# The bias of the first QKV product as a TensorE product, drained by ScalarE, and the LoRA product moved to the front

**Profiler page.** The page is one execution under the profiler, slowest core; times in us unless marked ns, Lnnn a source line. Parts: engine busy times, 40 slices in busy tenths (PEclk is TensorE's granted clock), DMA queues, the critical chain, the costliest instruction groups (busy, mean ns, idle before and its releaser), DMA issues.

```text
span 225.9 us, 4025 instructions; the slowest of 8 cores (223.4 to 225.9 us)
## 1 busy us (share of the span) xinstructions
PE 212.6 (94%) x1374; PEld 153.8 (68%) x1374; DVE 159.5 (71%) x482; ACT 140.8 (62%) x299; POOL 71.2 (32%) x88
## 2 busy tenths in 40 slices
PE   6499989999999999999999999999999999798993
PEld 5379767876667556567669659998875665454881
DVE  1298976999979899599544645777889996234551
ACT  2462687678747586796936791397396869475140
POOL 3914618209062200266341612253220007111020
PEclk9799999999999999999999999999999999999998
DMA  5897003000500020023161000000000000100011
GB/s 128 245 225 230 3 3 96 3 1 1 192 6 3 0 74 0 0 73 99 44 176 37 25 0 3 0 0 4 1 1 6 0 1 0 51 0 1 3 44 49
DMA packets 7252, 10.32 MB, mean 46 GB/s; under 512 B 2144, under 2 KB 3760, under 8 KB 7232
## 3 DMA queue, kind: packets, MB, share of 16 engines
q1 hardware_dynamic: 7232, 10.06, 15.5%
HBM read 8.91 MB, written 0.52 MB: 42 GB/s over the span
## 4 chain that ended last, share of the span: by engine, by line
PE 77%; DVE 7%; DMA 6%; ACT 4%; SPq 2%; issue 2%; POOL 0%; DVEq 0%; ACTq 0%
PE scores L896 12%; PE ctx_ps L915 11%; PE work L795 10%; PE work L865 9%; PE work L812 9%; PE work L818 8%; PE work L814 8%; PE scores L901 4%; DMA probs<-in_w 4%; DVE work L1110 3%; DMA QT<-minus_max 2%; PE work L997 1%; ACT QT L609 1%; PE work L998 1%; SPq L444 1%
## 5 line engine op out<-in xcount | busy, mean ns | idle before, releaser
L687 ACT ACTIVATE probs<-scores 128x512 f32<-128x512 f32 (+1 forms) x128 | 66.2, 571 | 24.1 <-PE scores L896 12.7
L896 PE MATMUL scores<-QT,KT 128*128 128x512 f32 (+1 forms) x128 | 46.2, 428 | 1.2 <-DMA QT<-minus_max 1.2
L865 PE MATMUL work<-KT,QT 128*128 128x384 f32 (+11 forms) x144 | 42.2, 380 | 0.9 <-ACT KT L666 0.6
L1110 DVE CUSTOM_DVE_ANT_0 work<-work,seen_sb 128x288 f32<-128x288 f32 (+7 forms) x64 | 34.7, 609 | 2.9 <-PE work L865 2.7
L865 PEld LDWEIGHTS work<-KT,QT 128*128 128x128 f32 x144 | 25.5, 190 | 8.4 <-DVE rowmax L1110 2.0
L915 PE MATMUL ctx_ps<-probs,V 128*32 128x512 f32 (+1 forms) x256 | 29.9, 573 | 0.0
L525 POOL TENSOR_TENSOR rstd<-veps,neghalf 128x1 f32<-128x1 f32 x14 | 7.8, 558 | 65.7 <-DVE veps L1035 65.7
L896 PEld LDWEIGHTS scores<-QT,KT 128*128 128x128 f32 x128 | 23.5, 190 | 7.0 <-DMA QT<-minus_max 2.1
L544 POOL TENSOR_TENSOR rot<-qk,sin_sb 128x160 f32<-128x160 f32 (+1 forms) x24 | 13.8, 593 | 32.4 <-DVE qk L1056 23.3
L1114 DVE TENSOR_REDUCE rowmax<-work 128x2 f32<-128x128 f32 (+7 forms) x48 | 20.0, 464 | 2.8 <-PE work L874 2.6
L812 PE MATMUL work<-w_hi,xT_hi 128*128 128x384 f32 (+1 forms) x64 | 20.3, 334 | 0.7 <-DVE w_lo L1197 0.3
(11 more groups left out here) (124 smaller groups left out, 436.7 us busy)
## 6 DMA issues: line engine op xcount, KB each, us to landing
stage<-in_w SPq DMA_DIRECT2D x6, 384.0 KB, 3.5
stage<-in_wd SPq DMA_DIRECT2D x4, 512.0 KB, 4.3
stage<-in_wf SPq DMA_DIRECT2D x2, 536.0 KB, 5.6
x_sb<-in_x SPq DMA_DIRECT2D x4, 256.0 KB, 5.8
probs<-in_w SPq DMA_DIRECT2D x2, 384.0 KB, 9.0
x_own<-x_sb SPq DMA_DIRECT2D x4, 128.0 KB, 2.7
out_x<-x_own SPq DMA_DIRECT2D x2, 256.0 KB, 2.1
b_sb<-in_b SPq DMA_DIRECT2D x1, 384.0 KB, 8.5
```

What stands on the lines that cost most here:

```text
L687: nc.scalar.activation(probs[:, s % RING, lo:hi], scores[:, s % SCORE_BANKS, lo:hi], ACT.Exp).then_inc(exp_done, 1)
L865: ins = nc.tensor.matmul(bank(unit)[:, 0:len(gs) * keys], QT[:, n % QRING, q, j * P:(j + 1) * P], KT[:, layer, gs[0]:gs[-1] + 1, 0:keys], ...
L896: ins = nc.tensor.matmul(scores[:, s % SCORE_BANKS, lo:hi], KT[:, layer, g, i * P:(i + 1) * P], QT[:, n % QRING, g // 2, lo:hi], start=Tru ...
L1110: drained(nc.vector.tensor_tensor_reduce(bank(unit)[:, 0:keys], bank(unit)[:, 0:keys], seen[:, BANK - keys:BANK], 1.0, MASKED, ALU.add, AL ...
```

**Starting point.**

- time, median of 3: 230.41 us (228.83 to 251.5)
- profiled execution, its own time: 227.69 us
- its span on the slowest core: 225.9 us (cores 223.4 to 225.9)
- busy, share of span: PE 94%, PEld 68%, DVE 71%, ACT 62%, POOL 32%
- chain that ended last, by engine: PE 77%, DVE 7%, DMA 6%, ACT 4%
- granted TensorE clock of the cores: 0.988 to 1.000
- the bias's broadcast: 384.0 KB, 8.5 us from issue to landing

**Reference program.**

```python
qkv = einsum('bsh,oh->bso', layernorm(x), w_qkv) + b_qkv     # 512 -> 768, first layer only
q, k, v = split(qkv)                                         # 32 query heads, 8 key heads, head size 16
q, k = rope(q), rope(k)
ctx = softmax(mask(q @ k.T * scale)) @ v
x = x + ctx @ w_dense.T + b_dense
# feed-forward with a mixture of LoRA cores:
result = y @ W_base.T + b_base
ax, probs = y @ A_w.T, softmax(y @ router_w.T)
result = result + (mix of cores by probs, applied to ax) @ B_w.T * SCALING
# the second layer is the same with Wq, Wk, Wv, Wo without bias, and the same feed-forward weights
```

**Patch.** Two rows of a zeroed 128 x 768 tile hold the bias's high and low part, and a 128 x 128 tile holds ones. Each half of QKV of the first layer now begins with a TensorE product of the ones and that tile, which puts the bias into PSUM ahead of the other twelve products. ScalarE copies V and Q, K out of PSUM; VectorE multiplies by the cosines straight from PSUM, and GpSimd by the sines from ScalarE's copy. The bias is loaded as two single rows in place of a broadcast to 128 partitions. The LoRA product and its two loads move to the front; the products of the first warm-up go from 10 to 14 and of the second from 8 to 3, those between the first row maxima stay at 2. The orders of the steps on all engines are spelled anew.

```diff
@@ -68,8 +68,9 @@
 SCORE_BANKS, WORK_BANKS = 3, 4
 
 
-WARM_START, WARM_SECOND, WARM_MAXIMA = 10, 8, 2
+WARM_START, WARM_SECOND, WARM_MAXIMA = 14, 3, 2
 QRING = 2
+BIAS_ROWS = (0, QB)
 
 ROPE_BASES = (1000000.0, 10000.0)
 SCORE_SCALES = (1.0 / HD, 1.0 / HD ** 0.5)
@@ -200,8 +201,6 @@
         return False
     if kind == "H" and engine != "scalar":
         return (at[0] < FIRST_CHUNKS) == (engine == "vector")
-    if kind == "QKV" and engine == "scalar":
-        return own_tile(at[0])
     if kind == "O" and engine == "vector":
         return at[1] == 1
     return kind != "add" or engine != "gpsimd" or (at[1] == 0 and not own_tile(at[0]))
@@ -231,22 +230,22 @@
 
 ORDER = {
     "tensor": spelled("tensor",
-        "ccddddgwhhhghhihhhgicjjjdhjhjjhcdghjjhhkihdgjjhkhhjjjhijhjgmmjjhhkknnjjjhohomkihjhjhjhjhjjhjdjjjhhkgjjmkihhjjh"
...
+        "wccdddgdhhhghhihhhgcijjdhjjhjhcdgjjhjhkihhdgjjhkhjjhjjhhkigmmjhjhjjhjjhjnnkihoohjjhjjhjdhmkkhhjjjgjjhkhhjjmnik"
...
     "vector": spelled("vector",
-        "ababIIccIIddeafedfdehhhebhhfhhhabcdhhehfcdhhhlfehfdhhhhhlmmehhlnnhhomhhhhhhfdhhlepmhhhhhfhhnnloqhphhhqrhhmlshh"
...
+        "abIabIcIIdecdfedaaefdhhhfehhbhhhfbcdhhhcedhhehhffldhhhlhhmmhhhhnnefhohhplhhdmqhhlhhhmnhhehhhfnhlopmhhhhrhlhhsm"
...
         "trJstJ"),
     "scalar": spelled("scalar",
-        "IbIbccIIffgfgifwbgcijjIbjjcjgfIijfjjgjjjjijjgjjjnnjjIjifjjjjjjjjjjgjiIjjjfjjjjjnjnjjjjgqijIjjjrqjjjjIjjjjjjnsj"
...
+        "IIbbcIIcddfdfgdfgfibgciwbjjdIIcjjjdgjjjiffdgjjjjjjigjjjjjjnnfiIjjjdjIjjjjgjjjjjinjjjjfjjjnjIIqjjjgijjjjjrjjjjj"
...
     "gpsimd": spelled("gpsimd",
-        "aadddadaeedddIIIeedppIqqIIIIpAAqDdpqADdADdDdIIpqpq"),
+        "aadddedaaeIddIdeepdIIIIpqqIIpAAqDdpqDAdADdDdIIpqpq"),
     "sync": spelled("sync",
-        "HiiHiiHHiiHiHHHHHiJJiiiiJJJJ"),
+        "HHiiHHiiiiHHHHiiiHiJJJiJHiJJ"),
 }
 
 UNITS = [unit for step in ORDER["tensor"] for unit in units_of(step)]
@@ -287,7 +286,8 @@
         wd_hi, wd_lo = [sb(f"wd_{part}", [P, KT_HID, HID], F32R) for part in ("hi", "lo")]
         wf_hi, wf_lo = [sb(f"wf_{part}", [P, KT_HID, HID + FFN_SMALL], F32R) for part in ("hi", "lo")]
         lora_sb = sb("lora_sb", [P, HID])
-        b1_sb = sb("b1_sb", [P, QKV])
+        b1_rows = sb("b1_rows", [P, QKV], F32R)
+        ones_sb = sb("ones_sb", [P, P], F32R)
         bd_sb = sb("bd_sb", [P, HID])
         bf_sb = sb("bf_sb", [P, HID])
         cos_sb = sb("cos_sb", [P, TILES, HD])
@@ -336,6 +336,7 @@
         probs = sb("probs", [P, RING, BANK])
 
         cores_sb, bw_sb = probs[0:RANK, 0, 0:P], probs[0:RANK, 1, :]
+        b1_sb = probs[:, 2:4, :].rearrange("p a c -> p (a c)")[:, 0:QKV]
         ctxT = sb("ctxT", [P, 2, BANK])
         rsum = sb("rsum", [P, 2, QPG * GH])
         ctxn = sb("ctxn", [P, HID])
@@ -380,6 +381,7 @@
         shift_ready = [sem(f"shift_ready{e}") for e in range(2 * TILES)]
         scores_filled, exp_done, pv_done, ctx_ready = sem("scores_filled"), sem("exp_done"), sem("pv_done"), sem("ctx_ready")
         negmx_ready, router_exp, u_ready = sem("negmx_ready"), sem("router_exp"), sem("u_ready")
+        rows_cleared, bias_hi, bias_ready, qk_ready = sem("rows_cleared"), sem("bias_hi"), sem("bias_ready"), sem("qk_ready")
         dve_mark = sem("dve_mark")
         out_stored = sem("out_stored")
 
@@ -449,11 +451,14 @@
 
 
             tile(0)
+            for row in BIAS_ROWS:
+                sp.dma_start(b1_sb[row:row + 1, :], b1.partition_broadcast(1)).then_inc(b1_loaded, 16)
             sp.dma_start(ident_sb[:], ident).then_inc(ident_loaded, 16)
             chunk(0)
+            sp.dma_start(cores_sb, cores_t).then_inc(lora_loaded, 16)
+            sp.dma_start(bw_sb, bw_t).then_inc(lora_loaded, 16)
             chunk(1)
             tile(1)
-            sp.dma_start(b1_sb[:], b1.partition_broadcast(P)).then_inc(b1_loaded, 16)
             sp.dma_start(cos_sb[:], cos).then_inc(tables_loaded, 16)
             sp.dma_start(sin_sb[:], sin).then_inc(tables_loaded, 16)
             chunk(2)
@@ -463,8 +468,6 @@
             sp.dma_start(eye_sb[:], eye).then_inc(masks_loaded, 16)
             sp.dma_start(later_sb[:], later).then_inc(masks_loaded, 16)
             sp.dma_start(seen_sb[:, BANK - QB:BANK], tail).then_inc(masks_loaded, 16)
-            sp.dma_start(cores_sb, cores_t).then_inc(lora_loaded, 16)
-            sp.dma_start(bw_sb, bw_t).then_inc(lora_loaded, 16)
             tile(2)
             sp.dma_start(bd_sb[:], bd.partition_broadcast(P)).then_inc(bd_loaded, 16)
             tile(3)
@@ -532,7 +535,10 @@
 
             def sine(n, hf):
 
-                wait_drained(pool, work_drained, ("QKV", n, hf))
+                if own_tile(n):
+                    wait_drained(pool, work_drained, ("QKV", n, hf))
+                else:
+                    pool.wait_ge(qk_ready, half_index(n, hf) + 1)
                 if half_index(n, hf):
 
                     pool.wait_ge(roped_ready, half_index(n, hf))
@@ -692,6 +698,10 @@
                 nc.scalar.activation(e8[:], f24[:, n % 2, RANK:FFN_SMALL], ACT.Exp, bias=negmx[:],
                                      accum_out=esum[:]).then_inc(router_exp, 1)
 
+            act.wait_ge(b1_loaded, 16 * len(BIAS_ROWS))
+            act.wait_ge(rows_cleared, 1)
+            for row in BIAS_ROWS:
+                nc.scalar.activation(b1_rows[row:row + 1, :], b1_sb[row:row + 1, :], ACT.Copy).then_inc(bias_hi, 1)
             for step in ORDER["scalar"]:
                 kind, *at = step
                 if kind == "ap1":
@@ -731,6 +741,18 @@
 
                     act.wait_ge(lora_filled, 1)
                     nc.scalar.activation(lora_sb[:], ctx_ps[:], ACT.Copy, scale=LORA_SCALE).then_inc(lora_ready, 1)
+                elif kind == "QKV" and not own_tile(at[0]):
+                    n, hf = at
+                    if half_index(n, hf) == 0:
+
+                        act.wait_ge(values_set, 1)
+                    wait_filled(act, work_filled, step)
+                    nc.scalar.activation(V[:, 0, n, GH * hf:GH * (hf + 1), 0:HD],
+                                         bank(step)[:, QKH:QKH + KH].rearrange("p (g d) -> p g d", d=HD), ACT.Copy)
+                    if half_index(n, hf) >= 2:
+
+                        act.wait_ge(sin_ready, half_index(n, hf) - 1)
+                    nc.scalar.activation(qk[:, half_index(n, hf) % 2, :], bank(step)[:, 0:QKH], ACT.Copy).then_inc(qk_ready, 1)
                 elif kind == "QKV":
 
                     act.wait_ge(slots_ready, half_index(*at) - 1)
@@ -798,19 +820,24 @@
             def columns(tile):
                 return [tile[:, k * P:(k + 1) * P] for k in range(KT_HID)]
 
-            def product(unit, turned, columns, weights, first, width, source, pieces=slice(0, KT_HID), opens=True, closes=True):
+            def product(unit, turned, columns, weights, first, width, source, pieces=slice(0, KT_HID), opens=True, closes=True,
+                        biased=False):
 
                 if opens:
                     open_unit(unit)
+                dst = bank(unit)[:, 0:width]
+                if biased:
+                    if unit == FIRST_PRODUCTS[0]:
+                        pe.wait_ge(bias_ready, 2)
+                    nc.tensor.matmul(dst, ones_sb[:], b1_rows[:, first:first + width], start=True, stop=False)
                 wait_turned(source)
-                dst = bank(unit)[:, 0:width]
                 pieces = range(KT_HID)[pieces]
                 for k in pieces:
                     if unit in FIRST_PRODUCTS and k % 2 == 0:
 
                         wait_split(pe, 2 * unit[2] + k // 2)
                     nc.tensor.matmul(dst, turned[0][:, k, columns], weights[0][:, k, first:first + width],
-                                     start=(opens and k == pieces[0]), stop=False)
+                                     start=(opens and not biased and k == pieces[0]), stop=False)
                     nc.tensor.matmul(dst, turned[0][:, k, columns], weights[1][:, k, first:first + width], start=False, stop=False)
 
                 wait_read(source)
@@ -830,7 +857,7 @@
 
                     product(("QKV", n, hf), x, slice(0, SHARE * P, SHARE), w, hf * QH, QH, ("xP", SHARE * m + 1))
                 else:
-                    product(("QKV", n, hf), x, tile_columns(n), w, hf * W_HALF, W_HALF, ("xT", n))
+                    product(("QKV", n, hf), x, tile_columns(n), w, hf * W_HALF, W_HALF, ("xT", n), biased=True)
 
             def turn_qk(n, hf):
                 if n == 0 and hf == 0:
@@ -1045,24 +1072,26 @@
 
                 unit, slot = ("QKV", n, hf), half_index(n, hf) % 2
                 heads = rotary_heads(n)
-                src = bank(unit)
-                if not own_tile(n):
-
-                    wait_filled(dve, work_filled, unit)
-                    bias = b1_sb[:, hf * (QKH + KH):(hf + 1) * (QKH + KH)]
-                    nc.vector.tensor_tensor(V[:, 0, n, GH * hf:GH * (hf + 1), 0:HD],
```

(58 more changed lines are left out.)

**After the run.** The edit cost 1.4% of the run time.

| | before | after |
|---|---|---|
| time, median | 229.62 us (4 runs) | 231.89 us (4 runs) |
| ratio to before | | 1.014 (95% interval 1.0094 to 1.0186) |
| span of the profiled execution, mean of 8 cores | 225.15 us | 228.28 us |
| second x tile issued / first used by VectorE, mean of 8 cores | 2.63 / 9.45 us | 4.20 / 10.38 us |
| first QKV product starts (after: with its bias product), mean of 8 cores | 13.19 us | 14.15 us |

The kernel became slower by 1.4%, about 3.2 us. One execution of each kernel fell in a slower state of the chip (251.5 and 247.65 us); the ratio leaves such executions out, the medians of the table do not. The page of the kernel after: busy time of the engines, and the chain that ended last.

What follows compares the result with a forecast made beforehand. A DMA-ScalarE-VectorE-TensorE chain bounds the front end to about 25 us, TensorE the rest. Gains of 1.1, 1.2 and perhaps 1 us less 1.0 us of bias products give about 2.3 us: 227.3 us, range 224.3 to 230.6.

Steps and rivals of the forecast that it cites:

- The LoRA product gives 1.1 us: Between Q's first transposes and first row maxima: two passes of 1.12 us move into TensorE's waiting time before 9 us.
- An earlier front end, 1.2 us: Front end: earlier splits and a shorter way from first QKV to rotated Q give about 1.2 us.
- 384 KB of the bias's broadcast gone: Front-end loads: removes 384 KB ahead of the first weights' last two chunks, the last of which kept ScalarE waiting.
- The shorter way from the first QKV product to the rotated Q: Front end, transposes now ahead of the fourth QKV product: with the earlier splits, about 1.2 us gained.
- VectorE's relief gives perhaps 1 us between 28 and 80 us: First layer: without 5.6 us of bias additions on VectorE, row maxima come sooner, gaining perhaps 1 us.
- The bias products cost 1.4 us, 1.0 us of it behind the front: TensorE, first layer's QKV: eight products of 0.175 us, about 1.0 us of them where TensorE has no idle time.
- The way to the other side, ScalarE holding TensorE up, to 234 us: Eight QKV drains of about 0.7 us precede ScalarE's exponentials, TensorE waits, time near 234 us; chance of slower 0.08.

**Why the prediction was wrong.**

The prediction was 227.3 us with a range up to 230.6 us; the change took 231.9 us, 1.014 times the kernel before (1.0094 to 1.0186).

**Main cause.** TensorE sets the pace of this kernel, and the change gave it more to do and more to wait for, while what it took off was VectorE's, where it gained nothing. How far TensorE falls behind is counted here as its lag: how much later than in the kernel before it has done the same amount of work, as a mean of eight cores. It fell behind by 1.4 us in the first 17 us, where the first turn of x (TensorE's transposition of the first tile) came 2.4 us and the second x tile 0.9 us later, the first QKV product ran at the low clock and two bias products were added; by 1.3 us from there to 97 us, of which the other six bias products are 0.8 to 1.05 us, while the earlier LoRA product and new waits about cancel; and by 1.5 us between 97 and 191 us, from the new order of the steps: with the new order alone the same 1.5 us appeared, with the new mechanism alone 0.2 us. It got 1.0 us back near 194 us, where a wait for a transfer fell away. All eight bias products together were worth about 1.2 us: left out, the time was 1.0089 times the kernel before (1.0058 to 1.012) instead of 1.014. Neither half of the change pays alone: the mechanism with the old order took 1.0197 times (1.0165 to 1.0229), the new order with the old mechanism 1.0185 times the kernel before (1.0143 to 1.0226).

**The LoRA product gives 1.1 us: right in kind, smaller in size.** From the third QKV product's start to the first row maxima's product the kernel before took 6.61 us, and the change without its bias products 5.87 us, as means of eight cores: 0.74 us. With the transposes now ahead of the fourth QKV product, TensorE waits 0.3 us more at them.

**An earlier front end, 1.2 us: wrong in sign, the step that failed first.** The prediction counted bytes: 384 KB of the bias's broadcast gone, so the last weight chunks come earlier. They did, and ScalarE no longer waited for them. But the first QKV product hung on something else: in four cores on the second x tile, in the other four on the first turn of x. Ahead of the second tile the change put four small loads more. Its issue went from 2.63 to 4.20 us and its first use from 9.45 to 10.38 us on average. The first turn went from 8.77 to 11.19 us, because ScalarE's new list normalises the first tile behind the split of the second weight chunk. The first QKV product started at 14.15 instead of 13.19 us. The clock added to it: on the slowest core TensorE sat idle for 2.9 us before the first turn, the granted clock fell to 0.50 from 12 to 16 us, and as a mean of eight cores the first QKV product took 3.20 us where 2.35 us were measured with more warm-up products, which kept the clock high in it. The shorter way from the first QKV product to the rotated Q did not show either: from the start of that product to the first row maxima's product it took 11.67 us, before 11.66, although the LoRA product was gone from in between.

**VectorE's relief gives perhaps 1 us between 28 and 80 us: wrong.** VectorE did fall from 11.08 to 9.66 us of 12 in the stretch from 40 to 52 us, but TensorE had no idle time there to give. Without the bias products TensorE still fell 0.6 us further behind between 34 and 97 us. Row maxima did not come sooner for it: averaged over the cores, TensorE's weight loads waited 3.1 us for them from 31 to 100 us, against 1.3 us over the same work in the kernel before, from 30 to 97 us. The new order makes these waits: with it alone they were 3.1 us, with the new mechanism in the old order 1.3 us.

**The bias products cost 1.4 us, 1.0 us of it behind the front: right.** Six of them took 0.8 us in the traces between 17 and 97 us, all eight 1.2 us in the times, where the intervals with and without them overlap.

**The new order of the steps: left out.** The prediction priced what the diff moves between engines and, but for the transposes now ahead of the fourth QKV product, took the re-spelled lists as free. Behind 97 us, where no bias, no early LoRA product and none of the handed-over copies are left, the new lists cost 1.5 us. The 1.0 us given back near 194 us was a transfer of the row maxima that TensorE waited for in six cores before and hardly after; a kernel that differed from the one before in two early loads alone lost that wait too.

**The way to the other side, ScalarE holding TensorE up, to 234 us:** the mechanism is real, its size in this change is not. With the old lists, the copies placed by hand in ScalarE's list, TensorE's weight loads waited for ScalarE 2.2 us over the work that the kernel before does between 30 and 97 us, instead of 0.8 us, and the time was 233.2 us. With the new lists it was 1.6 us, and with them, giving the copies back to VectorE made the time 1.0194 times the kernel before instead of 1.014, so there the handover did no harm.

**What stays open.** The 1.4 us of the first 17 us are not split by a run between the late tile, the late first turn and the clock: the run that moved the LoRA loads behind the tile and the first turn forward left the clock low, and the one with more warm-up products delayed the first turn in three cores. Which of the new lists costs the 1.5 us behind 97 us is not known. It was tried once, with the old lists from about 138 us on; behind the seam the lag grew by 0.5 us, but the seam itself had cost 3.6 us, in a wait for a transfer of the row maxima that the spliced list put behind two weight loads.

**What to carry to other kernels.**

Work taken from an engine that is not the limit bought nothing here, though in one stretch that engine was 92% busy (11.08 of 12 us); price first what the engine that is the limit gets in return, here 1.2 us for eight products. In a front end that waits for loads, find the loads and steps that the first product hangs on, and count the issues ahead of them as well as the bytes: with four small loads more in front the tile came 0.9 us later, which 384 KB less behind it did not make up for. A change that comes with re-spelled lists is two changes; each is to be priced, since here each alone cost no less than both together.

**What the hardware showed that was not expected.**

In the kernel before, the kernel after and eight variants of them the second x tile was used 6.2 to 7.2 us after its issue, as a mean of eight cores: issued at 2.63 us it was used at 9.45, at 3.3 us (behind the two bias rows) at 10.3 to 10.5, at 3.55 us (behind the two LoRA loads) at 10.0, at 4.2 us (behind all four) at 10.4 to 10.9. So small loads in front made the tile later in all nine kernels that had them, by 0.6 to 1.5 us. The delay does not simply follow the issue, and five kernels with the same loads in front differ by 0.5 us.

Warm-up products cost more here than the low clock that they were to prevent, which had made the first QKV product 0.85 us longer: when ten more were put ahead of the first turn, they took 4.01 us in one core at the low clock, and the tile that they kept waiting had been ready for 2.5 us.
